# Linear attention with expert layers on one Trainium2 core: low parts on GpSimd, VectorE's work reordered, larger tiles within chunks, scores ahead of the states' products

## The chip, the core and the metric

The kernel runs on one core of one Trainium2 chip. The metric is the time of one execution in device microseconds (us). Five engines work side by side: TensorE (PE in the profile, with its weight loads shown apart as PEld), VectorE (DVE), ScalarE (ACT), GpSimd (POOL) and SyncE (SP, which here only issues transfers). Each runs its own list of instructions in order and waits for the others through semaphores.

## What is computed

Eight batches of 512 tokens with 128 features pass through one layer of linear attention with 16 heads, an FFN, and a mixture of 8 experts of which each token takes two. The part that the change touches is the attention:

```python
Q = _phi((x @ Wq)...)          # phi(a) = elu(a) + 1
K = _phi((x @ Wk)...)
V = (x @ Wv)...
S = jnp.cumsum(einsum('bhti,bhtj->bhtij', K, V), axis=2)
z = jnp.cumsum(K, axis=2)
num = einsum('bhti,bhtij->bhtj', Q, S)
den = jnp.maximum(einsum('bhti,bhti->bht', Q, z), EPS_DEN)
out = (num / den) @ Wo
x = x + out;  h = _layernorm(x, g2, b2);  x = x + gelu(h @ Wf1) @ Wf2
```

## The kernel before, in words

**Steps.** The outer loop is over the batches b (8), the inner one over pairs of heads p (8), 64 steps g = 8b + p. All engines have a function `step(b, p)` of their own (PE L639, ACT L981, DVE L1398), and the order of calls in it is the engine's order of work, written by hand. What batch b - 1 still needs (its FFN, its layernorms, its routing to experts) is spread over the steps of batch b: the transposes of the attention's result at p = 2, the second layernorm and the first FFN product at p = 3, gelu and the second product at p = 4, the residual sum at p = 5, the gate at p = 6, the choice of experts at p = 7 and p = 0. GpSimd has one list for a batch, `sequence(b)` (L1873). After the 64 steps follows a tail in which 39 tiles of rows go through the experts.

**Chunks.** The 512 tokens of a batch are 4 chunks of 128. Inside a chunk the result is scores times V (`columns`, L566, the products at L580), between chunks it is Q times a running state (`across`, L583, L595). `scores` (L599, L603) forms the scores of all four chunks and both heads, `mask` on DVE (L1361) clears what lies above the diagonal, `states` on DVE (L1386, L1388) sums the states of three chunks, `normalise` (L1372 to L1376) divides by the denominator. In the odd chunks the two halves of 64 tokens stand swapped (`ordered`, L490), so that half-width products of two chunks fill PE's array together: the scores run in tiles of 64 rows by 64 columns, four at a time.

**High and low parts.** Each long product is three products of high and low parts (`split3`, L458; L460, L461, L464). A low part is a difference, formed on DVE by `low` (L1216). For the attention's result this goes: `otr` (PE, L474) transposes it into bank F; `ot_high` (ACT, L947) rounds it to the high part oT_hi; `ot_low` (DVE, L1355) subtracts; `wo_acc` (PE) multiplies one step later. In four of eight steps `ot_high` first copies bank F to a tile o_raw, and the low part is then formed from that (`saved`, L300):

```python
return (g + 1) % PAIRS in (7, 0, 1, 4) and g + 1 < B * PAIRS
```

Where it does so, the scores of two steps later, which write bank F again, wait for that copy (ot_raw), otherwise for the low part (ot_lo).

**PE's order in a step.** `columns(g - 1)`, at p = 2 and p = 3 some transposes, `across(g - 1)`, `scores(g)`, `keys_t(g)` (L616), then `q_proj`, `k_proj` of the next step, `wo_acc(g - 2)`, `v_proj` (L486, after the mask) and `otr(g - 1)`. DVE runs `states(g - 1)`, `ot_low(g - 2)`, `normalise(g - 1)`, `mask(g)`, then layernorm work, then `q_phis` and `k_phis` of the next step (L1345), which wait for ACT's exponentials (`q_exps`, `k_exps`, L966 to L974).

Of the kernel before, what the change touches and what calls it, by code (L numbers as in the profile page):

```python
# [30 lines left out]
P = 128  # L31
# [33 lines left out]
def build(nc, x_d, ln1_g, ln1_b, wq_d, wk_d, wv_d, wo_d, ln2_g, ln2_b, wf1_d, wf2_d,  # L65
# [5 lines left out]
    with ExitStack() as ctx:  # L71
# [156 lines left out]
        def ps(name, n):  # L228
# [27 lines left out]
        q_phi, k_phi, a_msk, s_part, s_sb, o_den, o_sb, ot_lo = (  # L256
            sem(n) for n in ("q_phi", "k_phi", "a_msk", "s_part", "s_sb", "o_den", "o_sb", "ot_lo"))
# [42 lines left out]
        def saved(g):  # L300

            return (g + 1) % PAIRS in (7, 0, 1, 4) and g + 1 < B * PAIRS
# [154 lines left out]
        def _(pe):  # L457
# [107 lines left out]

            def columns(g):  # L566
# [9 lines left out]
                pe.wait_ge(a_msk, g + 1)  # L576
                for c in range(CH):
                    for h in range(2):
                        for rows in HEADS:
                            pe.matmul((bkG, bkH)[h][rows, blk(c, DV1)], am[h][:, c, rows],  # L580
                                      va[:, c, 2 * p + h, :], start=(c == 0), stop=False)

            def across(g):  # L583

                cur = g % 2
                for c in range(1, CH):
# [4 lines left out]
                    if c == 2 and g + 1 < B * PAIRS:  # L591
                        pe.wait_ge(v_sb, min(CH + g + 1, 2 * CH * B))
                    for n, rows in enumerate(HEADS):
                        for h, hs in enumerate(HEADS):
                            mm = pe.matmul((bkG, bkH)[h][rows, blk(c, DV1)], qT[cur][hs, blk(2 * c + n, DH)],  # L595
                                           state[hs, c - 1, :], start=False, stop=(c == CH - 1))
                mm.then_inc(o_mm, 1)

            def scores(g):  # L599
# [7 lines left out]
                for c in range(0, CH, 2):  # L607
# [4 lines left out]
                mm.then_inc(sc_mm, 1)  # L612
# [26 lines left out]
            def step(b, p):  # L639
# [4 lines left out]
                if g > 0:  # L644
# [4 lines left out]
                    if p == 3 and not last:  # L649
                        b_free(g - 1)  # L650
                        front_t(b + 1)
                    across(g - 1)

                if g == 0:
                    pe.wait_ge(k_phi, 1)
                if g > 1 and saved(g - 2):
                    pe.wait_ge(ot_raw, saves(g - 2))
                elif g > 1:
                    pe.wait_ge(ot_lo, g - 1)
                if p == 4 and not first:  # L660
                    pe.wait_ge(gelu_sb, b * NF)
                scores(g)
# [232 lines left out]
        def _(act):  # L895
# [3 lines left out]
            def y_copy(b):  # L899
                act.wait_ge(wo_mm, PAIRS * (b + 1))  # L900
                to, at = (a.rearrange("p (c m j) -> p c m j", m=2, j=P) for a in (colT, bkY[:, :]))
                copy(to[:, :, 0, :], at[:, :, 0, :])
                to, at = (a[:, :, 1, :].rearrange("p c (m j) -> p c m j", m=2) for a in (to, at))
                copy(to, at[:, :, ::-1, :]).then_inc(yT_sb, 1)
# [76 lines left out]
            def step(b, p):  # L981
# [3 lines left out]
                if not first:  # L985
                    if p == 4:
                        gelus(b - 1, range(NF), (bkA, bkB, bkE, bkF))
# [217 lines left out]
        def _(dve):  # L1205
# [23 lines left out]
            def ln_apply(k, out, src, i, each=False):  # L1229
                dve.wait_ge(ln_r[k], i + 1)  # L1230
                for c in range(CH):
# [13 lines left out]
            def front_apply(b):  # L1245
                ln_apply(0, lambda c: xln[:, c, :], xln, b, each=(b == 0))
# [151 lines left out]
            def step(b, p):  # L1398
# [7 lines left out]
                if g > 1 and p != 4:  # L1406
                    ot_low(g - 2)
                if not first:
                    if p == 0 and b > 1:
                        place(b - 2, bkC[:, (CH - 1) * P:CH * P])  # L1410
                    if p == 2:
                        residual1(b - 1, bkA)
# [8 lines left out]
                if g > 0:  # L1421
                    normalise(g - 1)
                mask(g)
# [12 lines left out]
                if not first:  # L1436
                    if p == 5:
                        residual2(b - 1, bkB)
# [13 lines left out]
                if p == 1 and not last:  # L1452
                    front_apply(b + 1)
# [518 lines left out]
```

## Time and profile before

| what | us |
|---|---|
| median of three runs (lowest, highest) | 669.75 (669.48, 670.12) |
| the profiled execution's own time | 669.67 |
| its span in the profile | 667.9 |
| PE busy, share of the span | 647.3, 97% |
| DVE busy | 529.4, 79% |
| ACT busy | 446.4, 67% |
| POOL busy | 250.3, 37% |

About 1.8 us of the execution lie outside the span. PE's records overlap one another, since matmuls are pipelined, so its 97% do not say that it never waits: waits of a few tenths of a microsecond hide in the overlap. They are read from the starts of its instructions and from the idle time of the weight loads. An f32 product leaves two records each of load and matmul, so 16 products are 32 records.

### The profile page before, as it was taken

How to read it: one execution, taken by the hardware profiler on the slowest of the kernel's cores; microseconds unless marked ns; L12 is line 12 of the kernel's file. 1: busy time of each engine (PE TensorE's matmuls, PEld its weight loads, DVE VectorE, ACT ScalarE, POOL GpSimd, SP SyncE). 2: the span in 40 equal slices, each digit the busy share in tenths (PEclk: the TensorE clock that was granted, in tenths of full speed). 3: DMA queues.
4: the chain of work that ended last, by engine and by line, in shares of the span. 5: the costliest groups of instructions: out<-in, count | busy, mean ns of one | idle time of the engine just before them, and what ended most of it. 6: DMA issues, size and time to landing. Idle time of an engine off the chain costs nothing.

```text
span 667.9 us, 23411 instructions
## 1 busy us (share of the span) xinstructions
PE 647.3 (97%) x9380; PEld 552.2 (83%) x9380; DVE 529.4 (79%) x1568; ACT 446.4 (67%) x888; POOL 250.3 (37%) x285
## 2 busy tenths in 40 slices
PE   7999999999999999999999999999989999999995
PEld 6788878888888888788888888887779999999983
DVE  6877888887898788888878987888888788566684
ACT  5766685679557766866785577577646666666656
POOL 6400014135114312340352143123305767766675
PEclk9999999999999999999999999999999999999999
DMA  7440010011101000100111010001041234354446
GB/s 221 147 89 2 3 34 18 18 35 34 33 12 58 18 19 19 50 18 18 34 35 34 12 38 6 18 20 34 2 114 35 74 102 130 105 152 137 148 147 193
DMA packets 46956, 40.30 MB, mean 60 GB/s; under 512 B 9153, under 2 KB 41537, under 8 KB 46849
## 3 DMA queue, kind: packets, MB, share of 16 engines
q1 hardware_dynamic: 37264, 25.78, 14.1%
q0 software_dynamic: 4784, 10.39, 4.6%
q10 hardware_dynamic: 4800, 2.62, 1.4%
q8 instruction: 76, 1.25, 0.8%
q14 instruction: 32, 0.25, 0.1%
HBM read 23.12 MB, written 15.66 MB: 58 GB/s over the span
## 4 chain that ended last, share of the span: by engine, by line
PE 70%; DVE 15%; ACT 9%; issue 2%; DMA 1%; POOL 1%; DVEq 0%; SPq 0%; ACTq 0%; POOLq 0%
PE banks_o L786 9%; PE banks_sc L603 5%; PE banks_o L580 5%; PE bank_u L616 4%; PE banks_o L595 3%; PE bank_q L460 3%; PE bank_q L464 3%; PE bank_q L461 3%; DVE work L1345 3%; PE bank_u L573 3%; PE bank_k L460 2%; PE banks_sc L474 2%; ACT work L974 2%; PE banks_sc L460 2%; PE bank_k L464 2%
## 5 line engine op out<-in xcount | busy, mean ns | idle before, releaser
L1804 POOL DMA_INDIRECT routed_rows<-routed,slot x64 | 63.1, 985 | 139.6 <-DVE slot L1341 104.7
L897 ACT ACTIVATE work<-bank_u 128x384 f32<-128x384 f32 x64 | 31.4, 491 | 71.9 <-PE bank_u L616 71.6
L1361 DVE TENSOR_TENSOR work<-banks_sc,causal 128x1024 f32<-128x1024 f32 x64 | 77.7, 1215 | 0.0
L786 PE MATMUL banks_o<-w,work 128*128 x624 | 76.2, 276 | 0.1
L786 PEld LDWEIGHTS banks_o<-w,work 128*128 128x128 f32 x624 | 73.0, 192 | 0.5 <-issue 0.3
L580 PE MATMUL banks_o<-v_aug,work 128*64 128x65 f32 x2048 | 70.7, 222 | 0.0
L580 PEld LDWEIGHTS banks_o<-v_aug,work 128*64 128x64 f32 x2048 | 65.3, 138 | 0.0
L1345 DVE SCALAR_TENSOR_TENSOR work<-bank_k,work 128x512 f32<-128x512 f32 x64 | 44.1, 689 | 21.0 <-ACT work L974 21.0
L1345 DVE SCALAR_TENSOR_TENSOR work<-bank_q,work 128x512 f32<-128x512 f32 x64 | 43.9, 686 | 18.8 <-ACT work L968 18.4
L603 PE MATMUL banks_sc<-work 64*64 64x128 f32 (+1 forms) x2048 | 55.4, 246 | 3.3 <-DVE oT_lo L1216 2.5
L1794 POOL TENSOR_TENSOR gT_lo<-work,gT_hi 128x512 fp32r<-128x512 f32 x28 | 37.2, 1348 | 50.4 <-DVE gT_hi L1275 50.4
L603 PEld LDWEIGHTS banks_sc<-work 64*64 64x64 f32 x2048 | 49.0, 134 | 6.0 <-DVE oT_lo L1216 3.9
L1907 POOL DMA_INDIRECT expert_results<-work,xg_more x40 | 40.6, 1016 | 19.2 <-issue 10.4
L966 ACT ACTIVATE work<-bank_q 128x512 f32<-128x512 f32 x64 | 38.4, 599 | 14.1 <-PE bank_q L464 13.7
L1907 POOL DMA_INDIRECT expert_results<-work x38 | 38.5, 1013 | 21.4 <-ACT work L1106 13.7
L1376 DVE TENSOR_TENSOR work<-banks_o,rden 128x512 f32<-128x512 f32 x64 | 44.3, 692 | 2.2
L968 ACT ACTIVATE work<-work 128x512 f32<-128x512 f32 x64 | 40.5, 633 | 2.0
L974 ACT ACTIVATE work<-work 128x512 f32<-128x512 f32 x64 | 40.4, 631 | 2.0
L1772 POOL TENSOR_SCALAR ve<-mv 128x4 f32<-128x4 f32 x24 | 4.7, 194 | 96.9 <-DVE mv L1226 96.6
L595 PE MATMUL banks_o<-state,work 64*64 64x65 f32 x1536 | 38.2, 227 | 1.3 <-DVE state L1386 1.3
L972 ACT ACTIVATE work<-bank_k 128x512 f32<-128x512 f32 x64 | 37.4, 584 | 3.1 <-PE bank_k L464 2.8
L474 PEld LDWEIGHTS banks_sc<-ident,work 128*128 128x128 f32 x256 | 31.9, 141 | 8.5
(336 smaller groups left out, 1825.9 us busy)
## 6 DMA issues: line engine op xcount, KB each, us to landing
work<-in_L_attn_x SPq DMA_DIRECT2D x16, 256.0 KB, 3.1
xg_more<-routed_rows SPq DMA_DIRECT2D x20, 132.0 KB, 2.3
work<-routed_rows SPq DMA_DIRECT2D x19, 132.0 KB, 2.3
stage<-in_L_ffn_w SPq DMA_DIRECT2D x8, 256.0 KB, 2.7
moe_input<-routed SPq DMA_DIRECT2D x8, 256.0 KB, 2.2
work<-moe_input ACTq DMA_DIRECT2D x8, 256.0 KB
v_aug<-expert_results SPq DMA_DIRECT2D x4, 512.0 KB, 6.3
out<-work SPq DMA_DIRECT2D x6, 256.0 KB, 4.3
```

Of the source, the lines that this page charges most:

```text
L460: pe.matmul(out, w[0][:, wcols], m[0][:, mcols], start=first, stop=False)
L474: mm = pe.transpose(out[:, blk(c)], src(c), ident[:, :])
L580: pe.matmul((bkG, bkH)[h][rows, blk(c, DV1)], am[h][:, c, rows], va[:, c, 2 * p + h, :], start=(c == 0), stop=False)
L595: mm = pe.matmul((bkG, bkH)[h][rows, blk(c, DV1)], qT[cur][hs, blk(2 * c + n, DH)], state[hs, c - 1, :], start=False, stop=(c == CH - 1))
L603: mm = pe.matmul((bkE, bkF)[h][HEADS[n], at], kT[g % 2][hs, blk(2 * c + n, DH)], qT[g % 2][hs, at], start=True, stop=True)
L786: mm = pe.matmul(Y[t % 2][:, blk(k)], hTe[t % 2][:, f, blk(k)], w2[:, bass.ds(e[t] * F + f * D, D)], start=(f == 0), stop=(f == NF - 1))
L974: act.activation(e_k, e_k, ACT.Exp, scale=-1.0).then_inc(k_exp, 1)
L1345: return dve.scalar_tensor_tensor(out=out, in0=pre[:, :], scalar=0.0, in1=e, op0=ALU.max, op1=ALU.add)
L1361: dve.tensor_tensor(am_all.rearrange("p (x m) s -> p x (m s)", m=2), sc_banks.rearrange("p (x s) -> p x s", s=2 * P), causal[:, :, :].rear ...
L1376: dve.tensor_tensor(on.rearrange("p c (h j) -> p h c j", h=2), o4[:, :, :, 0:DH], rden[:, :].rearrange("p (h c) -> p h c", h=2).unsqueeze( ...
L1804: pool.indirect_dma_start(rows_d, bass.IndirectOffsetOnAxis(slot[:, k, c:c + 1], 0), routed[:, c, k, :], None).then_inc(sct, 16)
L1907: pool.indirect_dma_start(res_d, bass.IndirectOffsetOnAxis(xg[n][:, k, D:D + 1].bitcast(U32), 0), yw[t % YRING][:, k, :], None).then_inc(r ...
```

## The change

- **Low parts.** `ot_high` now copies to o_raw in every step. From batch 1 on, four of eight low parts (needed at p = 5, 6, 7 and 0) are formed by GpSimd at four new places of `sequence`, the others stay on DVE. Scores wait for the copy alone, never for a low part.
- **DVE's order.** At p = 2 the first residual sum stands ahead of `ot_low`, at p = 5 the second one ahead of `mask`; the front layernorm at p = 1 is split round `q_phis`.
- **Tiles within chunks.** The 16 products at L580 become 8 and 4 products of 128 rows by 64 columns and 4 of 64 by 64 (after: L597, L603, L607). The halves land in other rows (`landing`), which `otr` puts right for the chunks 2 and 3, so that `y_copy` on ACT is one copy instead of two.
- **Scores in front.** Except at p = 2, 3 and 4, the scores of two chunks stand ahead of `across`, and those of the other two behind it.
- **FFN.** The second product of the first FFN layer goes to bank E and the third to bank B (before: B, then E), and gelu reads them in that order.

```diff
         def saved(g):
-            return (g + 1) % PAIRS in (7, 0, 1, 4) and g + 1 < B * PAIRS
+            return g + 1 < B * PAIRS
+        def by_pool(g):
+            return (g + 2) % PAIRS in (5, 6, 7, 0) and PAIRS <= g + 2 < B * PAIRS
+        def low_formed(g):
+            mine = by_pool(g)
+            return (ot_lo_pool if mine else ot_lo), sum(by_pool(n) == mine for n in range(g + 1))
...
             def otr(g):
                 pe.wait_ge(o_sb, g + 1)
-                turn(bkF, lambda c: on[:, c, :]).then_inc(ot_mm, 1)
+                for c in range(CH):
+                    at = bkF[:, blk(c)].rearrange("p (m j) -> p m j", m=2)
+                    mm = pe.transpose(at if c < CH // 2 else at[:, ::-1, :], on[:, c, :], ident[:, :])
+                mm.then_inc(ot_mm, 1)
             def wo_acc(g):
-                pe.wait_ge(ot_lo, g + 1)
+                pe.wait_ge(*low_formed(g))
...
+            def landing(c, n):
+                return HEADS[c // 2 if n == c % 2 else 1 - c // 2]
             def columns(g):
...
                 pe.wait_ge(a_msk, g + 1)
+                for cs in ((0, 2), (1, 3)):
+                    for h in range(2):
+                        for c in cs:
+                            pe.matmul((bkG, bkH)[h][landing(c, 1 - c % 2), blk(c, DV1)], am[h][:, c, HEADS[1 - c % 2]],
+                                      va[:, c, 2 * p + h, :], start=(cs == (0, 2)), stop=False)
+                for c in (0, 2, 1, 3):
+                    h = 1 - c % 2
+                    pe.matmul((bkG, bkH)[h][landing(c, c % 2), blk(c, DV1)], am[h][:, c, HEADS[c % 2]],
+                              va[:, c, 2 * p + h, :], start=False, stop=False)
                 for c in range(CH):
-                    for h in range(2):
-                        for rows in HEADS:
-                            pe.matmul((bkG, bkH)[h][rows, blk(c, DV1)], am[h][:, c, rows],
-                                      va[:, c, 2 * p + h, :], start=(c == 0), stop=False)
+                    h = c % 2
+                    pe.matmul((bkG, bkH)[h][landing(c, c % 2), blk(c, DV1)], am[h][HEADS[h], c, HEADS[h]],
+                              va[HEADS[h], c, 2 * p + h, :], start=False, stop=False)
...
+                behind_t = (p == 2 and not first) or (p == 3 and not last) or (p == 4 and not first)
+                if g > 0 and behind_t:
                     across(g - 1)
-                if g == 0:
-                    pe.wait_ge(k_phi, 1)
-                if g > 1 and saved(g - 2):
+                pe.wait_ge(k_phi, g + 1)
+                if g > 0:
+                    pe.wait_ge(v_sb, min(CH + g, 2 * CH * B))
+                if g > 1:
                     pe.wait_ge(ot_raw, saves(g - 2))
-                elif g > 1:
-                    pe.wait_ge(ot_lo, g - 1)
                 if p == 4 and not first:
                     pe.wait_ge(gelu_sb, b * NF)
-                scores(g)
+                if g > 0 and not behind_t:
+                    scores(g, (0,))
+                    across(g - 1)
+                    scores(g, (2,))
+                else:
+                    scores(g, (0, 2))
...
                     if p == 3:
                         a_free(g)
                         ffn1(b - 1, 0, bkA)
+                        pe.wait_ge(v_sb, CH + g + 1)
+                        ffn1(b - 1, 1, bkE)
                         b_free(g)
-                        ffn1(b - 1, 1, bkB)
-                        pe.wait_ge(v_sb, CH + g + 1)
-                        ffn1(b - 1, 2, bkE)
-                        pe.wait_ge(ot_lo, g)
+                        ffn1(b - 1, 2, bkB)
+                        pe.wait_ge(ot_raw, saves(g - 1))
                         ffn1(b - 1, 3, bkF)
...
+                if p == 2 and not first:
+                    residual1(b - 1, bkA)
-                if g > 1 and p != 4:
+                if g > 1 and p != 4 and not by_pool(g - 2):
                     ot_low(g - 2)
...
                 if g > 0:
                     normalise(g - 1)
+                if p == 5 and not first:
+                    residual2(b - 1, bkB)
                 mask(g)
...
+            def ot_low(g):
+                pool.wait_ge(ot_hi, g + 1)
+                pool.tensor_tensor(oT[1][:, :], o_raw[:, :], oT[0][:, :].bitcast(F32), ALU.subtract
+                                   ).then_inc(ot_lo_pool, 1)
```

How the orders move, at three places. **PE at p = 0 of a batch**, from the products of V with the keys (bank_u) to the scores (banks_sc); banks_o is the attention's result. Before:

```order
L573 MATMUL bank_u<-v_aug,work 64x65 x5
L580 MATMUL banks_o<-v_aug,work 64x65 [waits a_msk]
L580 MATMUL banks_o<-v_aug,work 64x65 x15
L595 MATMUL banks_o<-state,work 64x65 [waits s_part]
L595 MATMUL banks_o<-state,work 64x65 x3
L595 MATMUL banks_o<-state,work 64x65 [waits v_sb,s_part]
L603 MATMUL banks_sc<-work 64x128 [waits ot_raw]
L603 MATMUL banks_sc<-work 64x128 x3
L603 MATMUL banks_sc<-work 64x64 x4
```

And with the change:

```order
L590 MATMUL bank_u<-v_aug,work 64x65 x5
L597 MATMUL banks_o<-v_aug,work 64x65 [waits a_msk]
L597 MATMUL banks_o<-v_aug,work 64x65 x7
L603 MATMUL banks_o<-v_aug,work 64x65 x4
L607 MATMUL banks_o<-v_aug,work 64x65 x4
L628 MATMUL banks_sc<-work 64x128 [waits ot_raw,v_sb,k_phi]
L628 MATMUL banks_sc<-work 64x128 x3
L628 MATMUL banks_sc<-work 64x64 x4
L620 MATMUL banks_o<-state,work 64x65 [waits s_part]
L620 MATMUL banks_o<-state,work 64x65 x3
```

Half of the scores, with three waits, now stand between the products within chunks and the first product that needs a state.

**DVE at the start of p = 2**, from the states to the division; bank_q holds the transposed attention result there, and L1257 (L1287) is the residual sum. Before:

```order
L1386 COPY state<-bank_u 128x65 [waits u_mm]
L1388 TENSOR_TENSOR state<-bank_u,state 128x65 [waits s_part] x2
L1216 TENSOR_TENSOR oT_lo<-o_raw,oT_hi 128x512 [waits ot_hi]
L1257 TENSOR_TENSOR work<-bank_q,work 128x512 [waits ld_xres,yt_mm]
L1372 TENSOR_SCALAR den<-banks_o 128x8 [waits o_mm]
```

And with the change:

```order
L1416 COPY state<-bank_u 128x65 [waits u_mm]
L1418 TENSOR_TENSOR state<-bank_u,state 128x65 [waits s_part] x2
L1287 TENSOR_TENSOR work<-bank_q,work 128x512 [waits ld_xres,yt_mm]
L1246 TENSOR_TENSOR oT_lo<-o_raw,oT_hi 128x512 [waits ot_hi]
L1402 TENSOR_SCALAR den<-banks_o 128x8 [waits o_mm]
```

The sum that waits for PE's transposes now stands ahead of the low part that waits for ACT.

**ACT from the end of p = 3 to the gelus of p = 4**; v_aug is V, work<-bank_u the keys of the step. Before:

```order
L897 ACTIVATE v_aug<-banks_sc 128x8x64 [waits v_mm]
L897 ACTIVATE oT_hi<-banks_sc 128x512 [waits ot_mm]
L897 ACTIVATE work<-bank_u 128x384 [waits kt_mm]
L929 ACT_TABLE_LOAD
L929 ACTIVATE work<-bank_q 128x512 [waits ff1_mm]
```

And with the change:

```order
L930 ACTIVATE v_aug<-banks_sc 128x8x64 [waits v_mm]
L930 ACTIVATE o_raw<-banks_sc 128x512 [waits ot_mm]
L930 ACTIVATE oT_hi<-o_raw 128x512 [waits ot_raw]
L930 ACTIVATE work<-bank_u 128x384 [waits kt_mm]
L959 ACT_TABLE_LOAD
```

One copy more stands ahead of the table load and the four gelus.

## Rows read from the trace of the kernel before

**Rows 1.** Busy time by engine over one batch (stretch and its length, then PE, PEld, DVE, ACT, POOL)

```profile
205.56:267.08 61.52, 61.11 (x1025) 50.50 (x1021) 51.92 (x155) 42.97 (x77) 18.77 (x20) 1.00 0.09 28
```

**Rows 2.** Timeline of PE, start of a step p = 0: start, duration, line

```profile
251.25 0.57 PE L573 MATMUL bank_u<-v_aug,work 128*64 128x65 f32 x12
251.65 1.10 PE L580 MATMUL banks_o<-v_aug,work 128*64 128x65 f32 x32
252.68 0.58 PE L595 MATMUL banks_o<-state,work 64*64 64x65 f32 x24
253.08 0.85 PE L603 MATMUL banks_sc<-work 64*64 64x128 f32 x32
```

**Rows 3.** Waits of PE's weight loads, whole span: us in total, times, longest

```profile
PEld banks_sc L486 <- DVE work L1361: 4.3, 14, 0.4
PEld banks_sc L603 <- DVE oT_lo L1216: 3.9, 10, 0.4
PEld bank_k L460 <- DVE work L1279: 3.0, 7, 0.4
PEld bank_k L460 <- DVE work L1345: 2.9, 6, 0.5
PEld banks_o L595 <- DVE state L1386: 1.7, 3, 0.7
PEld bank_u L573 <- ACT work L897: 1.4, 1, 1.4
```

**Rows 4.** Timeline of PE at p = 4, p = 5, p = 6 and p = 7

```profile
222.41 0.87 PE L603 MATMUL banks_sc<-work 64*64 64x128 f32 x32
...
234.31 0.40 PE L464 MATMUL bank_y<-oT_lo,wo_hi 128*128 128x512 f32 x1
234.69 0.50 PE L460 MATMUL bank_k<-hT_hi,wk_hi 128*128 128x512 f32 x1
235.03 0.39 PE L461 MATMUL bank_k<-hT_hi,wk_lo 128*128 128x512 f32 x1
235.26 0.39 PE L464 MATMUL bank_k<-hT_lo,wk_hi 128*128 128x512 f32 x1
...
241.34 0.40 PE L460 MATMUL bank_y<-oT_hi,wo_hi 128*128 128x512 f32 x1
...
245.87 0.58 PE L595 MATMUL banks_o<-state,work 64*64 64x65 f32 x24
246.45 0.90 PE L603 MATMUL banks_sc<-work 64*64 64x128 f32 x32
```

**Rows 5.** Timeline of DVE, from the states of p = 2 to the layernorm of p = 3

```profile
204.95 0.69 DVE L1216 TENSOR_TENSOR oT_lo<-o_raw,oT_hi 128x512 fp32r<-128x512 f32 x1 [0.29 <-ACT oT_hi L897]
205.56 0.69 DVE L1257 TENSOR_TENSOR work<-bank_q,work 128x512 f32<-128x512 f32 x1
...
212.02 1.11 DVE L1232 TENSOR_SCALAR work<-work,mv,rstd 128x128 f32<-128x128 f32 x4
```

**Rows 6.** Timeline of ACT at p = 3 and p = 4, at p = 5, and where it saves o_raw (p = 0)

```profile
217.88 0.59 ACT L897 ACTIVATE oT_hi<-banks_sc 128x512 fp32r<-128x512 f32 x1
218.36 0.50 ACT L897 ACTIVATE work<-bank_u 128x384 f32<-128x384 f32 x1
...
221.14 1.10 ACT L929 ACTIVATE work<-banks_sc 128x512 f32<-128x512 f32 x2
...
237.33 0.59 ACT L897 ACTIVATE oT_hi<-banks_sc 128x512 fp32r<-128x512 f32 x1
...
257.96 0.59 ACT L897 ACTIVATE o_raw<-banks_sc 128x512 f32<-128x512 f32 x1
258.59 0.63 ACT L897 ACTIVATE oT_hi<-o_raw 128x512 fp32r<-128x512 f32 x1
```

**Rows 7.** Groups by line and shape, whole span: subtractions on POOL and DVE (busy, mean ns)

```profile
L1794 POOL TENSOR_TENSOR gT_lo<-work,gT_hi 128x512 fp32r<-128x512 f32 x28 | 37.2, 1348 | 50.4 <-DVE gT_hi L1275 50.4
L1216 DVE TENSOR_TENSOR w_lo<-stage,w_hi 128x512 fp32r<-128x512 f32 x8 | 8.0, 1003 | 0.0
```

More of the change, by code:

```diff
@@ L254, in build @@
             sem(n) for n in ("q_relu", "q_exp", "k_relu", "k_exp", "v_sb", "kt_sb", "ot_raw", "ot_hi", "yT_sb"))
[L256 to L257 removed]
+        q_phi, k_phi, a_msk, s_part, s_sb, o_den, o_sb, ot_lo, ot_lo_pool = (
+            sem(n) for n in ("q_phi", "k_phi", "a_msk", "s_part", "s_sb", "o_den", "o_sb", "ot_lo", "ot_lo_pool"))
         ln_st, ln_mv, ln_ve, ln_r, ln_x = ([sem(f"{a}{n}") for n in range(3)]
@@ L590, in across, with scores @@
                         pe.wait_ge(s_sb, g + 1)
-                    if c == 2 and g + 1 < B * PAIRS:
-                        pe.wait_ge(v_sb, min(CH + g + 1, 2 * CH * B))
-                    for n, rows in enumerate(HEADS):
+                    for n in range(2):
                         for h, hs in enumerate(HEADS):
-                            mm = pe.matmul((bkG, bkH)[h][rows, blk(c, DV1)], qT[cur][hs, blk(2 * c + n, DH)],
+                            mm = pe.matmul((bkG, bkH)[h][landing(c, n), blk(c, DV1)], qT[cur][hs, blk(2 * c + n, DH)],
                                            state[hs, c - 1, :], start=False, stop=(c == CH - 1))
                 mm.then_inc(o_mm, 1)
-            def scores(g):
+            def scores(g, pairs):
                 def part(c, n, queries):
@@ L605, in part @@
                     return mm
-                for c in range(0, CH, 2):
+                for c in pairs:
                     part(c, 0, slice(0, P))
@@ L611, in scores @@
                     mm = part(c + 1, 0, LOW)
-                mm.then_inc(sc_mm, 1)
+                if pairs[-1] == CH - 2:
+                    mm.then_inc(sc_mm, 1)
             def keys_t(g):
@@ L900, in y_copy @@
                 act.wait_ge(wo_mm, PAIRS * (b + 1))
[L901 to L904, printed above, removed]
+                copy(colT, bkY[:, :]).then_inc(yT_sb, 1)
             def front_scale(b, reuse):
@@ L986, in step @@
                     if p == 4:
-                        gelus(b - 1, range(NF), (bkA, bkB, bkE, bkF))
+                        gelus(b - 1, range(NF), (bkA, bkE, bkB, bkF))
                         exp_table()
@@ L1227, in ln_stats, with ln_apply @@
                 ins.then_inc(ln_mv[k], 1)
-            def ln_apply(k, out, src, i, each=False):
+            def ln_apply(k, out, src, i, each=False, chunks=range(CH)):
                 dve.wait_ge(ln_r[k], i + 1)
-                for c in range(CH):
+                for c in chunks:
                     ins = dve.tensor_scalar(out(c), src[:, c, :], mv[k][:, c, 0:1], rstd[k][:, c:c + 1],
@@ L1243, in front_stats, with front_apply @@
                 ln_stats(0, xln, b)
-            def front_apply(b):
-                ln_apply(0, lambda c: xln[:, c, :], xln, b, each=(b == 0))
+            def front_apply(b, chunks=range(CH)):
+                ln_apply(0, lambda c: xln[:, c, :], xln, b, each=(b == 0), chunks=chunks)
             def front_low(b, par):
@@ L1452, in step @@
                 if p == 1 and not last:
-                    front_apply(b + 1)
+                    front_apply(b + 1, (0, 1))
                 if nxt:
                     q_phis(g + 1, (g + 1) % 2)
+                if p == 1 and not last:
+                    front_apply(b + 1, (2, 3))
                 if p == 3 and not first:
@@ L1877, in paced @@
                         scatter_chunk(b - 2, c)
+                if b > 0:
+                    ot_low(b * PAIRS - 2)
                 paced(0)
```

7 lines of the change are left out of this document (4 added, 3 removed).

## The prediction

> **What bounds the kernel now.** I read the busy times by batch first, then PE's timeline of one batch, then its waits, then the timelines of DVE and ACT at the places that PE waits for. One of the alike batches takes 61.52 us, and PE has a record running in 61.11 of them [rows 1]; the other engines have 10 us or more to spare over the batch. So PE sets the pace, and two things can shorten a batch: less work on PE, and the short waits that its overlapping records hide. The wait view shows them: weight loads held by the mask 14 times, by low parts 10 times, by the second residual sum 7 times, by k's phi in the FFN 6 times, 14.1 us together [rows 3]. A wait for long does not cost its whole length, since a weight load runs ahead of its product. At p = 5 k_proj starts 0.38 us after the product before it (234.31 to 234.69) and its own successor 0.34 later, where plain products follow each other by 0.23 (235.03 to 235.26) [rows 4]: a loss of 0.25, against 0.43 in the wait view [rows 3]. I take 0.17 off each wait between long products and nothing off the waits of the scores, which follow short ones.
>
> PE is not the bound all through. From the low part of p = 2 (204.95, after a wait of 0.29 for ACT) to the layernorm of p = 3 (212.02) DVE has work without a gap [rows 5], and the transposes of p = 3 wait for its end. From there ACT takes over: its last two gelus end at 222.24 (221.14 + 1.10) [rows 6], and the scores of p = 4, which write their banks, start at 222.41 [rows 4]. ACT is thus 0.17 from being the bound there; I count 0.1, since a signal takes part of it.
>
> **The change, part by part**, always for one batch from the scores of p = 4 to the next such scores.
>
> *Tiles within chunks.* The 32 records of L580 take 1.03 us from start to start (251.65 to 252.68), 32 ns each, two tiles at a time; the 24 records of L595, four tiles at a time, take 0.40, 17 ns each [rows 2]. The change makes 24 records of the first kind and 8 of the second: 0.77 + 0.14 = 0.91, so 0.12 less a step. The new pairs have mates from different chunks, with different data streaming through them; L573, whose mates differ in both operands as well, takes 0.40 for 12, 33 ns each [rows 2], so I expect them to pair as before. Bounds: 0 (quads no faster than pairs) and 0.25 (half of all the records at 17 ns). The number of changes of tile size in a step stays. It counts in the five steps in which PE is last, p = 5, 6, 7, 0 and 1: 0.60.
>
> *Scores without the low part, and in front.* At p = 6 the scores wait 0.39 for a low part (3.9 over 10 [rows 3]); with o_raw always saved they wait for ACT's copy only, which is done earlier by a whole low part. At p = 7 the scores start 0.58 after the 24 records of L595 (245.87 to 246.45 [rows 4]), where 0.40 is plain: 0.18. Together 0.57. Half of the scores is 0.4 us of work (32 records in 0.85 [rows 2]) between the products within chunks and the first state, which covers what the shorter products take away from DVE's time for the states. The moved wait for V's copy and for phi of k ahead of the scores had ended by then in all of these steps, and nothing stands behind it that DVE or ACT need sooner.
>
> *Second residual sum ahead of the mask* (p = 5): 0.25, as above. The mask then comes 0.6 later (a sum as long as L1257, 205.56 to the next, with 0.69 [rows 5]), under k_proj and the product before it, which hide it with about 0.1 to spare. If that is gone, v_proj waits.
>
> *First residual sum ahead of the low part* (p = 2): PE's transposes are done when the states are, so DVE's unbroken stretch starts without its 0.29 of waiting [rows 5]: 0.29 for all up to the layernorm of p = 3. The low part that now follows is wanted only two products later.
>
> *Low parts on GpSimd* take 0.6 us off DVE at p = 5, 6, 7 and 0. At p = 0 that lets the mask come before v_proj, which waits 0.3 in the mean of 14 (4.3 us [rows 3]); I take 0.20 for p = 0 and nothing more for p = 2. On GpSimd such a subtraction takes 1.35 [rows 7]. Tightest is p = 6: before, ACT forms the high part at 237.33 and wo_acc wants the low part at 241.34 [rows 4, 6], 4.0 later. PE's gains in between (0.12 twice, 0.39) leave 3.4; the copy, the high part and GpSimd's subtraction need 0.63 + 0.63 + 1.35 = 2.6. It fits with 0.8 to spare, and the other three steps have more. What stands behind it in GpSimd's list (a root for a layernorm, the copy of the routed rows, the scatters) waits for later events anyway.
>
> There the Trainium skill speaks against the change: its GPSIMD Engine Reference, Key points, says that GpSimd shares its SBUF interfaces with VectorE and contends with VectorE instructions that have two SBUF inputs. The trace agrees in that w_lo, a subtraction on DVE that runs beside GpSimd's, takes 1.00 in the mean, where oT_lo from o_raw takes 0.69 [rows 5, 7]. By the sum this costs nothing, since at the four places DVE has operations that read one operand from PSUM or a layernorm; by the rule at its worst, with GpSimd's time doubled to 2.7, it is the third rival.
>
> *The extra copies on ACT* at p = 2, 3, 5 and 6. At p = 2, 5 and 6 ACT idles afterwards, or its next work waits for PE. At p = 3 the copy stands ahead of the keys' copy, the table load and the gelus, which fill ACT without a gap. Before, the high part holds ACT for 0.48 (217.88 to 218.36); with the saving it is 0.63 for the copy (257.96 to 258.59) and between 0.48 and 0.63 for the high part [rows 6]: 0.63 to 0.78 more, I take 0.70, and 0.60 after the 0.1 of slack. This is a loss, and it swallows what PE saves at p = 2, 3 and 4: its shorter products, and the reordered FFN products, which give 0.31 (2.9 over 6, less 0.17 [rows 3]).
>
> The single y_copy, the split layernorm at p = 1 and the reversed transposes: nothing, each under a wait for PE or for ACT's exponentials of its own size.
>
> **The sum** for a batch: 0.60 + 0.57 + 0.25 + 0.29 + 0.20 - 0.60 = 1.31. Six such spans lie between the scores of p = 4 in batch 1 and in batch 7: 7.9. Before them: p = 5 and 6 of batch 0 give 0.12 + 0.39 each, four plain steps 0.12 each, one of the two waits of L595 for a state in batch 0 0.4 (1.7 over 3 [rows 3]; the other one only moves to the mask), batch 1's p = 2 0.29, and the copy of p = 3 costs 0.60 twice, in batch 0 because L573 already waits 1.4 for ACT there [rows 3]: 1.0. After them: p = 5 with 0.37, p = 6 with 0.12 + 0.39 and 0.5 for the third wait for a state: 1.4; the tail only moves. Together 10.3. The profiled execution took 669.67, which gives **659.4 us**; the median of the runs is 0.08 above that execution, less than I can tell.
>
> **Rivals.**
> 1. *The copies on ACT do not bind.* If ACT has more room than the timeline shows, the 0.60 is not lost and PE's savings at p = 3 and 4 count, 0.12 twice and 0.31: 1.15 more in seven batches, 651.4. Against it: its rows before the gelus follow one another without a gap [rows 6]. Chance 0.12.
> 2. *DVE becomes the bound at p = 5, 7 and 0.* The states' products end 0.4 later against the step, so the division and the mask do too, and at p = 5 the mask has the residual sum ahead of it. If v_proj then waits for the mask, 0.25, 0.18, 0.20 and three times 0.12 go, 1.0 a batch at the worst, 666; with two thirds of it, 664.7. For it: v_proj waits for the mask already [rows 3]. Against it: 0.6 of low part leaves DVE in each of these steps. Chance 0.16.
> 3. *GpSimd's low part comes late at p = 6.* At 2.7 us it overruns the 0.8 by 0.6, in seven batches 4.2: 663.6. Chance 0.06.
> 4. *Slower: the new mates do not run together.* If two tiles fed from different chunks take turns, each of the 24 records costs up to twice 32 ns, 1.55 + 0.14 against 1.03, 0.66 a step and 42 us in 64 steps, some 697 with the other gains kept. It turns the sign once a record of the 24 takes 42 ns: then the step has lost 0.11, 7 us in all, against the 5.7 that the rest gains and 1.3 of doubt. Against it stands L573 [rows 2]. Chance 0.04.
> 5. *Gains and the copies cancel*: ACT also holds the scores at p = 6 and 7, which now wait for its copy right after the products within chunks. At 0.6 twice a batch the sum is about nothing. Chance 0.05.
>
> **The numbers.** A measurement of this kernel tells about 0.2% (1.3 us) from no change. The forecast, with its bounds (copy 0.63 to 0.78, tiles 0 to 0.25), has 0.57 and alone spans 654 to 664; the range takes in rivals 1 to 3: 651 to 665, with some 0.13 left out. Faster: forecast and rivals 1 to 3, less what in rival 2 is worse than its price, 0.88. Within 0.2%: 0.06. Slower: rival 4 and accidents, 0.06.
>
> **What would show it.** Right: from the products within chunks to the next kind of record 0.91 instead of 1.03; no wait of the scores for a low part, and at p = 4 a new one of about 0.8 to 1.0 for gelu; k_proj without its wait for the residual sum; a batch of 60.2 instead of 61.5. Wrong: scores of p = 4 that follow the states' products by 0.4 (rival 1), v_proj waiting for the mask at p = 5 or 0 (rival 2), wo_acc waiting for POOL (rival 3), products within chunks of more than 1.03 (rival 4).

## The result and the profile after

The change makes the kernel **slower**: 672.98 us (672.17 to 674.11, median of 8 runs) against 670.43 (669.48 to 671.52) for the kernel before in the same session, a ratio of 1.0035 with a 95% interval of 1.0025 to 1.0045. The prediction was 659.4, faster with a chance of 0.88, in a range of 651 to 665: wrong in sign and outside its range.

The span after is 670.9 us; PE is busy for 636.5 of it (95%), DVE for 526.4, ACT for 466.6, POOL for 290.0. One alike batch, as [rows 1] (window, length, then PE, PEld, DVE, ACT, POOL):

```profile
205.30:267.33 62.03, 59.89 (x1021) 49.49 (x1025) 51.53 (x149) 45.43 (x81) 24.16 (x24) 1.00 0.09 28
```

PE works 1.22 less per batch, and the batch is 0.51 longer: PE now waits. Where, the lengths of the steps tell, each from the first weight load of the products for the states (bank_u, 12 records) to the next such load on PEld's timeline, in an alike batch. "Predicted" is before less the terms that the prediction named for the step; the last two columns are experiments told below.

| step | before | predicted | after | narrow_low | pool_timed |
|---|---|---|---|---|---|
| p = 5 | 7.03 | 6.66 | 6.73 | 6.73 | 6.72 |
| p = 6 | 7.71 | 7.20 | **8.07** | 7.11 | 7.33 |
| p = 7 | 6.82 | 6.52 | **7.11** | 6.69 | 6.69 |
| p = 0 | 6.55 | 6.23 | 6.30 | 6.21 | 6.20 |
| p = 1 | 6.31 | 6.19 | 6.20 | 6.20 | 6.21 |
| p = 2 to 4 | 27.09 | 27.40 | 27.62 | 27.63 | 26.96 |
| batch | 61.51 | 60.20 | 62.03 | 60.57 | 60.11 |

Three of six places came out within 0.07. The loss sits at p = 6 (0.87 more than predicted) and p = 7 (0.59), with 0.22 at p = 2 to 4.

What happens at p = 6 and 7 is seen when the timelines of GpSimd, VectorE and PE of the changed kernel are laid side by side (start, duration; in brackets the idle time before and what ended it). First p = 6, then p = 7, then p = 0:

```profile
239.36 1.27 POOL L1832 TENSOR_TENSOR oT_lo<-o_raw,oT_hi 128x512 fp32r<-128x512 f32 x1 [0.46 <-ACT oT_hi L930]
239.11 2.12 DVE L1262 TENSOR_SCALAR routed<-work,mv,rstd 128x128 f32<-128x128 f32 x4
241.28 0.66 PE L483 MATMUL bank_k<-ident,routed 128*128 128x128 f32 x4 [0.75 <-DVE routed L1262]
...
247.05 1.28 POOL L1832 TENSOR_TENSOR oT_lo<-o_raw,oT_hi 128x512 fp32r<-128x512 f32 x1 [5.09 <-ACT oT_hi L930]
247.29 1.09 DVE L1328 TENSOR_TENSOR lg<-lg,lmax 128x32 f32<-128x32 f32 x1
250.60 0.19 PEld L495 LDWEIGHTS banks_sc<-wv_hi,hT_hi 128*128 128x128 f32 x1 [0.33 <-DVE work L1391]
...
253.47 1.27 POOL L1832 TENSOR_TENSOR oT_lo<-o_raw,oT_hi 128x512 fp32r<-128x512 f32 x1 [5.14 <-ACT oT_hi L930]
254.20 0.57 DVE L1361 CAST routed<-dest 128x8 uint32<-128x8 f32 x1
```

At all three places a VectorE operation that works from SBUF alone does not end before GpSimd's subtraction has (not every such operation is held: see the last section). At p = 7 GpSimd runs from 247.05 to 248.33, and a subtraction of 128x32 that took 0.19 before takes 1.09 and ends at 248.38. At p = 0 GpSimd ends at 254.74 and the cast of 128x8 at 254.77. At p = 6 GpSimd stands in the middle of the four operations of the layernorm, which end at 241.23, where their plain 1.11 [rows 5] would have ended at 240.22, and PE's transposes of the routed rows wait 0.75 for them. In the kernel before, the groups of the same three operations of VectorE were these (count, then busy time and mean ns):

```profile
L1232 DVE TENSOR_SCALAR routed<-work,mv,rstd 128x128 f32<-128x128 f32 x32 | 9.0, 346 | 1.3 <-POOL rstd L1775 1.3
L1298 DVE TENSOR_TENSOR lg<-lg,lmax 128x32 f32<-128x32 f32 x8 | 1.5, 192 | 0.3
L1331 DVE CAST routed<-dest 128x8 uint32<-128x8 f32 x8 | 1.3, 165 | 0.0
```

The waits of PE's weight loads over the whole span show the same (us, times, longest), beside the wait of PE for the gelus at p = 4:

```profile
PEld banks_sc L495 <- DVE work L1391: 7.1, 26, 0.6
PEld bank_k L483 <- DVE routed L1262: 6.9, 7, 1.0
...
PE banks_sc L628 <- ACT work L959: 5.2, 7, 0.8
```

The scores' wait for low parts (3.9 in [rows 3]) is gone, as is k_proj's for the residual sum. In their place stand the transposes of the routed rows, with up to 1.0 each, and v_proj waits for the mask 26 times, not 14.

At p = 4 ACT's timeline carries the extra copy, and the scores stand behind the last gelu, as predicted:

```profile
218.28 0.59 ACT L930 ACTIVATE o_raw<-banks_sc 128x512 f32<-128x512 f32 x1
218.90 0.63 ACT L930 ACTIVATE oT_hi<-o_raw 128x512 fp32r<-128x512 f32 x1
219.44 0.47 ACT L930 ACTIVATE work<-bank_u 128x384 f32<-128x384 f32 x1
...
222.68 0.62 ACT L959 ACTIVATE work<-banks_sc 128x512 f32<-128x512 f32 x1
223.43 0.90 PE L628 MATMUL banks_sc<-work 64*64 64x128 f32 x32 [0.80 <-ACT work L959]
```

### The profile page after: what moved, and what is told of

It is laid out like the page before. It is cut to its first block, busy times and chain, and to the rows that moved or that the text cites. A ratio compares the mean times of both kernels' runs of the same rounds, so it can differ in the third digit from the quotient of the medians.

```text
span 670.9 us, 23435 instructions
## 1 busy us (share of the span) xinstructions
PE 636.5 (95%) x9380; PEld 544.0 (81%) x9380; DVE 526.4 (78%) x1540; ACT 466.6 (70%) x912; POOL 290.0 (43%) x313
## 4 chain that ended last, share of the span: by engine, by line
PE 59%; DVE 23%; ACT 12%; issue 3%; DMA 2%; POOL 1%; DVEq 0%; ACTq 0%; SPq 0%; POOLq 0%
PE banks_o L819 10%; PE banks_sc L628 4%; DVE work L1391 4%; DVE work L1375 3%; PE bank_u L590 3%; PE bank_u L642 2%; PE banks_o L597 2%; PE bank_q L469 2%; ACT work L959 2%; PE banks_sc L517 2%; PE bank_q L473 2%; PE bank_q L470 2%; DVE routed L1262 2%; DVE stats L1251 2%; PE banks_sc L469 2%
## 5 line engine op out<-in xcount | busy, mean ns | idle before, releaser
L1832 POOL TENSOR_TENSOR oT_lo<-o_raw,oT_hi 128x512 fp32r<-128x512 f32 x28 | 36.1, 1288 | 87.6 <-ACT oT_hi L930 87.5
L628 PE MATMUL banks_sc<-work 64*64 64x128 f32 (+1 forms) x2048 | 62.5, 245 | 7.4 <-ACT work L959 5.2
L628 PEld LDWEIGHTS banks_sc<-work 64*64 64x64 f32 x2048 | 53.2, 134 | 9.0 <-issue 7.7
L930 ACT ACTIVATE oT_hi<-o_raw 128x512 fp32r<-128x512 f32 x63 | 39.7, 631 | 2.0
L597 PE MATMUL banks_o<-v_aug,work 128*64 128x65 f32 x1024 | 40.9, 221 | 0.0
L590 PEld LDWEIGHTS bank_u<-v_aug,work 128*64 128x64 f32 x768 | 27.7, 137 | 13.4 <-issue 11.2
```

The costliest lines, as they stand in the source:

```text
L590: mm = pe.matmul(bkC[hs, blk(c, DV1)], ktok[:, c, hs], va[:, c, 2 * p + h, :], start=True, stop=True)
L597: pe.matmul((bkG, bkH)[h][landing(c, 1 - c % 2), blk(c, DV1)], am[h][:, c, HEADS[1 - c % 2]], va[:, c, 2 * p + h, :], start=(cs == (0, 2)) ...
L628: mm = pe.matmul((bkE, bkF)[h][HEADS[n], at], kT[g % 2][hs, blk(2 * c + n, DH)], qT[g % 2][hs, at], start=True, stop=True)
L930: return act.activation(out, src, ACT.Copy)
```

## The experiments

**Theory 1**: GpSimd's subtraction holds up VectorE operations that work from SBUF alone (layernorm, the logits' subtraction, the cast) until it ends, and the copy at p = 3 holds up the gelus. **Theory 2** takes different forms: the new order, the extra waits or the tiles cause the long steps, or VectorE slows whatever it does beside GpSimd. Each ratio is to the kernel before, with its 95% interval.

### Low parts back on VectorE: dve_low

```diff
-            return (g + 2) % PAIRS in (5, 6, 7, 0) and PAIRS <= g + 2 < B * PAIRS
+            return False
```

(and GpSimd's four calls of `ot_low` go.)

> All low parts on DVE again, at their old place; everything else as changed. Theory 1: GpSimd's subtraction holds up DVE's operations that work from SBUF alone (layernorm of p = 6: 2.12 us for four where 1.11 is plain; the subtraction of the maxima at p = 7: 1.09 for 0.19). Then those durations go back to 1.1 and 0.19, but 0.6 us of low part stands ahead of them again, so a batch goes from 62.0 to about 61.5 and the time to 669 to 670. Theory 2: the extra copies on ACT are the whole loss and GpSimd is innocent: a batch stays at 62.0 or more, 673 or above.

Measured: 671.81 us, 1.0022 [1.0013, 1.0031], a batch of 61.95 (p = 6 7.90, p = 7 6.97, p = 0 6.54). By the groups of VectorE's instructions (count, then busy time and mean ns) layernorm and logits are back at their durations of before:

```profile
L1262 DVE TENSOR_SCALAR routed<-work,mv,rstd 128x128 f32<-128x128 f32 x32 | 9.1, 346 | 1.3 <-POOL rstd L1808 1.3
L1328 DVE TENSOR_TENSOR lg<-lg,lmax 128x32 f32<-128x32 f32 x8 | 1.5, 192 | 0.3
```

The durations agree with theory 1, but the time lies 1.8 above its range and below that of theory 2. The low part again stands ahead of the layernorm at p = 6 and of the logits at p = 7, and its 0.6 there costs nearly as much as GpSimd's hold. So this run alone does not decide; narrow_low and pool_timed below change the hold and leave VectorE's order alone.

### The copy at p = 3 undone: no_copy_p3

```diff
-            return g + 1 < B * PAIRS
+            return g + 1 < B * PAIRS and g % PAIRS != 2
```

(and the two waits of PE on that copy become waits for the low part.)

> The copy to o_raw at p = 3 is left out, the high and low part there come from the bank as before; everything else as changed. Theory 1: only the wait of the scores of p = 4 for the gelus shrinks, by 0.6 to 0.7 a batch in seven batches and in batch 0: 668 to 669; the late layernorm at p = 6 and the late logits at p = 7 stay (2.1 and 1.1 us). Theory 2: with the critical copy gone the change shows its gain: under 664.

Measured: 667.27 us, 0.9954 [0.9940, 0.9967]. p = 4 falls from 10.03 to 9.31 and p = 3 of batch 0 from 8.84 to 8.19, and p = 5 to 1 stay as they were. p = 2 to 4 together fall from 27.62 to 26.95: the copy costs 0.67 a batch. The time is 0.7 below theory 1's range and well above theory 2's bound.

### Both, with VectorE's low parts behind layernorm and logits: dve_late_no_copy

```diff
+                behind = not first and p in (6, 7, 0)
-                if g > 1 and p != 4 and not by_pool(g - 2):
+                if g > 1 and p != 4 and not behind and not by_pool(g - 2):
                     ot_low(g - 2)
...
+                if behind and not by_pool(g - 2):
+                    ot_low(g - 2)
                 if g > 0:
                     normalise(g - 1)
```

> Both of the above, and at p = 6, 7 and 0 DVE forms the low part behind the layernorm, the logits and the placing, ahead of the division. Theory 1: neither collision nor copy is left, about 1.9 us a batch less than the change: 659 to 662, faster than both kernels by over 1%. Theory 2: as no_copy_p3 or slower by DVE's 0.6 in three steps: 664 to 670.

Measured: 662.77 us, 0.9886 [0.9871, 0.9901]: 0.8 above theory 1's range and below theory 2's, and faster than both kernels. p = 6 takes 7.35, p = 7 6.81, p = 0 6.55 (there the mask, with 0.6 of low part ahead of it, is late again).

### The kernel before with idle subtractions on GpSimd: before_pool_extra

```diff
+            def extra(g):
+                if extras[0]:
+                    pool.wait_ge(ex_done, extras[0])
+                extras[0] += 1
+                pool.wait_ge(ot_hi, g + 1)
+                pool.tensor_tensor(xg_more[:, 0:T], wk[0][:, 0:T].bitcast(F32), wk[1][:, 0:T].bitcast(F32), ALU.subtract
+                                   ).then_inc(ex_done, 1)
```

(called at the four places of `sequence` in batches 1 to 6; nobody reads the result.)

> The kernel before, with an extra subtraction on GpSimd of tiles that nobody waits for, at the four places of the change, in batches 1 to 6. It adds work to GpSimd alone. Theory 1: DVE's layernorm at p = 6 and its operations at p = 7 and p = 0 stretch where they meet it, 0.5 to 1.0 us a batch: 674 to 677. Theory 2: GpSimd has 40 us of idle time a batch, nobody waits for the result: no change, within 1 us of the kernel before.

Measured: 676.43 us, 1.0085 [1.0071, 1.0099]. Work that nobody waits for costs 6 us. Most of it falls on p = 0 (7.50 instead of 6.55), 0.13 on p = 6 (7.84) and nothing on p = 7 (6.81), where GpSimd is done before the logits' subtraction begins. At p = 0 the cast ahead of PE's next work takes 793 ns in the mean, 165 before (VectorE's groups), and PE waits for what stands behind it.

```profile
L1331 DVE CAST routed<-dest 128x8 uint32<-128x8 f32 x8 | 6.3, 793 | 0.0
```

The wait, among those of PE's weight loads:

```profile
PEld bank_u L616 <- DVE base L1333: 4.4, 5, 0.9
```

Theory 2's form here, no change, falls: the order, the tiles and the waits are those of before, and the hold costs time all the same.

### The same places, a short subtraction: narrow_low

The changed kernel; GpSimd's subtractions are cut to 8 of the 512 columns, so the other 504 columns of these low parts are not formed.

```diff
-                pool.tensor_tensor(oT[1][:, :], o_raw[:, :], oT[0][:, :].bitcast(F32), ALU.subtract
+                pool.tensor_tensor(oT[1][:, 0:8], o_raw[:, 0:8], oT[0][:, 0:8].bitcast(F32), ALU.subtract
```

> The changed kernel, but each of GpSimd's 28 subtractions covers 8 of the 512 columns (the other columns of those low parts are left as they were, so the attention's products take stale low parts there); places, waits and signals stay. Theory 1 (GpSimd's subtraction stops VectorE's SBUF-only work for as long as it runs): p = 6 falls from 8.07 to 7.2 to 7.4, p = 7 from 7.11 to 6.5 to 6.8, p = 0 stays at 6.2 to 6.3, a batch takes 60.6 or a little more, 662 to 664 us. Theory 2 (the scores in front, the tiles or the extra waits cause the long p = 6 and p = 7): 672 to 673, p = 6 stays at 8.0. p = 4 stays at 10.0 by either.

Measured: 663.00 us, 0.9896 [0.9879, 0.9912], 10.0 below the change. With GpSimd at 216 ns the layernorm is back at 346:

```profile
L1262 DVE TENSOR_SCALAR routed<-work,mv,rstd 128x128 f32<-128x128 f32 x32 | 9.0, 346 | 1.3 <-POOL rstd L1808 1.3
...
L1832 POOL TENSOR_TENSOR oT_lo<-o_raw,oT_hi 128x8 fp32r<-128x8 f32 x28 | 6.0, 216 | 94.2 <-ACT oT_hi L930 94.2
```

Same order, same waits, same signals; only the length of GpSimd's instruction differs. p = 6 loses 0.96, more than forecast, and p = 7 0.42; a batch loses 1.46 in all, seven batches 10.2. This shows theory 1 as the cause of the long p = 6 and p = 7. What is left at p = 7, 0.17 over the prediction, goes with a new wait, that of the products for the ranks on the choice of experts:

```profile
247.44 0.18 PE L568 MATMUL bank_u<-chosen,before 128*128 128x40 bf16 x1 [0.22 <-DVE chosen L1353]
```

### GpSimd's low part at p = 0 alone: pool_p0

```diff
-            return (g + 2) % PAIRS in (5, 6, 7, 0) and PAIRS <= g + 2 < B * PAIRS
+            return (g + 2) % PAIRS == 0 and PAIRS <= g + 2 < B * PAIRS
```

on dve_late_no_copy.

> The version with late low parts on VectorE and no copy at p = 3 (662.8), but with the low part of p = 0 alone given back to GpSimd. Theory 1: at p = 0 the subtraction meets only the cast of 0.16 us, which has room, and takes 0.6 off VectorE ahead of the mask, so p = 0 falls from 6.55 to 6.30 and a batch from 60.58 to 60.33: 660.5 to 661.5. Theory 2 (any of GpSimd's subtractions costs more than it saves): 663 or more.

Measured: 662.69 us, 0.9886 [0.9869, 0.9902], no gain, and p = 0 at 6.60. My forecast took p = 0 over from the changed kernel, where the cast began 0.73 after GpSimd's subtraction and took 0.57. Here p = 7 is shorter and GpSimd starts later against VectorE: the cast begins 0.44 after GpSimd's start, takes 0.87, and again ends 0.03 after GpSimd:

```profile
248.81 1.28 POOL L1837 TENSOR_TENSOR oT_lo<-o_raw,oT_hi 128x512 fp32r<-128x512 f32 x1 [11.45 <-ACT oT_hi L932]
...
249.25 0.87 DVE L1363 CAST routed<-dest 128x8 uint32<-128x8 f32 x1
```

The size of the forecast failed and the mechanism held: how long an operation is held depends on where in GpSimd's run it begins.

### The order of the larger tiles: pool_p0_order

```diff
-                for c in (0, 2, 1, 3):
+                for c in (2, 0, 3, 1):
```

> As pool_p0, but the four products behind the first eight within chunks go in the order of chunks 2, 0, 3, 1 instead of 0, 2, 1, 3. In the changed kernel these eight records take 0.335 us (42 ns each) against 29 ns for the sixteen ahead of them. Theory A: the first of the four lands in the same half of the array as the last of the eight, so two that should run together follow one another; with the new order they take 0.24, a step 0.1 less, a batch 0.5 less: 4 us below pool_p0, about 657. Theory B (the time belongs to the change of tile size behind them): within 1 us of pool_p0.

Measured: 662.98 us, 0.9889 [0.9872, 0.9905], no difference from pool_p0. The order of halves is not what makes these eight records longer (42 ns each against 29 for those ahead of them). Whether the change of tile size behind them does was not shown.

### All scores behind the states' products: scores_behind

```diff
+                behind_t = True
                 if g > 0 and behind_t:
                     across(g - 1)
```

on pool_p0.

> As pool_p0, but all the scores stand behind the products with the state in every step, as before the change. Theory A (as predicted, half of the scores covers VectorE's time for the states): 0.1 to 0.3 more in p = 5, 6, 7, 0 and 1, 4 to 12 us above pool_p0, with waits of the state's products for VectorE. Theory B (the states are there anyway once the products within chunks end): within 1 us of pool_p0.

Measured: 663.73 us, 0.9896 [0.9880, 0.9913], and the batch is that of pool_p0 (60.77 and 60.67 in batches 2 and 3, against 60.76 and 60.69). The median is 1.0 above pool_p0, at the edge of what theory B allows and far from theory A's 4 to 12: in an alike batch the scores in front are worth nothing. The state's products wait for VectorE three times, 1.7 us in all, as before [rows 3].

### The tiles alone: tiles_only

The kernel before with the change's `landing`, `columns`, `otr`, `y_copy` and the rows in `across`.

> The kernel before with the larger tiles within chunks alone (with their landing rows, the transposes and the single y_copy that belong to them); scores, low parts and VectorE's order as before. By the trace of the changed kernel (0.96 in place of 1.03, 0.07 a step) at p = 5, 6, 7, 0 and 1: 0.35 a batch, about 667.5 us. By the prediction (0.12 a step): 665.5. If the state's products then wait for VectorE: 670.

Measured: 668.49 us, 0.9976 [0.9967, 0.9985], between the first two forecasts and the third. The timeline of PE at p = 1:

```profile
256.78 0.57 PE L581 MATMUL bank_u<-v_aug,work 128*64 128x65 f32 x12
257.18 0.64 PE L588 MATMUL banks_o<-v_aug,work 128*64 128x65 f32 x16
257.65 0.40 PE L594 MATMUL banks_o<-v_aug,work 128*64 128x65 f32 x8
257.98 0.34 PE L598 MATMUL banks_o<-v_aug,work 64*64 64x65 f32 x8
258.15 0.53 PE L613 MATMUL banks_o<-state,work 64*64 64x65 f32 x24
258.50 0.85 PE L621 MATMUL banks_sc<-work 64*64 64x128 f32 x32
```

From L588 to L613 0.97 pass (1.03 in [rows 2]), from L613 to the scores 0.35 (0.40): 0.11 together. Steps p = 1 and p = 5 are shorter by just that (0.11, 0.12). At p = 6, 7 and 0 nothing is gained (7.71, 6.81, 6.54): the scores now wait for a low part 17 times, 5.7 us in all, and v_proj for the mask 4.9 (10 times, 3.9 and 4.3 in [rows 3]).

### The hold cut into four: quarters

```diff
-                pool.tensor_tensor(oT[1][:, :], o_raw[:, :], oT[0][:, :].bitcast(F32), ALU.subtract
-                                   ).then_inc(ot_lo_pool, 1)
+                for c in range(CH):
+                    ins = pool.tensor_tensor(oT[1][:, c * P:(c + 1) * P], o_raw[:, c * P:(c + 1) * P],
+                                             oT[0][:, c * P:(c + 1) * P].bitcast(F32), ALU.subtract)
+                ins.then_inc(ot_lo_pool, 1)
```

> The changed kernel with GpSimd's subtraction cut into four of 128 columns each. Theory 1a (each instruction of GpSimd stops VectorE until that instruction ends): the logits' subtraction takes 0.2 to 0.55 in place of 1.09, p = 7 is 0.3 or more shorter than 7.11, p = 6 at most a little shorter than 8.07; 667 to 671 us. Theory 1b (VectorE stays stopped while GpSimd has more of the kind to do): 672 to 674, the logits' subtraction at 1.0 or more.

Measured: 668.01 us, 0.9966 [0.9956, 0.9977]; p = 7 at 6.69, p = 6 at 7.60 (more of a gain than forecast), p = 0 at 6.50. The time and the logits' 267 ns are as by theory 1a: VectorE is held by one instruction of GpSimd at a time. The four pieces last longer together, though (1.70 instead of 1.27), and at p = 0, which is 0.20 longer than in the changed kernel, they catch two more operations of the slots (L1364 387 ns and L1367 370 in the mean, 210 and 160 there).

```profile
L1833 POOL TENSOR_TENSOR oT_lo<-o_raw,oT_hi 128x128 fp32r<-128x128 f32 x112 | 48.2, 463 | 84.1 <-ACT oT_hi L930 84.0
...
L1328 DVE TENSOR_TENSOR lg<-lg,lmax 128x32 f32<-128x32 f32 x8 | 2.1, 267 | 0.3
```

### GpSimd's low parts where VectorE reads PSUM: pool_timed

```diff
+                if b > 1:
+                    pool.wait_ge(rt_sb, b - 1)
                 if b > 0:
                     ot_low(b * PAIRS - 2)
...
+                    pool.wait_ge(ln_x[2], b)
                     ot_low(b * PAIRS + 4)
                     duplicate(b - 1)
+                    pool.wait_ge(lg_st, 2 * b)
                     ot_low(b * PAIRS + 5)
```

on no_copy_p3.

> The changed kernel without the copy at p = 3, with all its low parts on GpSimd as in the change, but at p = 6 GpSimd also waits for the end of norm3's four operations, at p = 7 for the subtraction of the logits' maximum, at p = 0 for the last cast of the slots; after these VectorE works from PSUM (division, mask). Theory 1 (only VectorE operations from SBUF alone are stopped): p = 6 at 7.1 to 7.3, p = 7 at 6.7, p = 0 at 6.2, p = 4 at 9.3, a batch of 59.9, 657 to 659 us, the best so far. Theory 2 (GpSimd's subtraction slows any work of VectorE, or comes too late for wo_acc): p = 6 over 7.5, division or mask longer than 0.69 or 1.21, 662 or more.

Measured: **659.60 us**, 0.9839 [0.9827, 0.9852], the best version: 13 us below the change with the same arithmetic; 5.7 of them are the copy (no_copy_p3), 7.7 the new waits of GpSimd. GpSimd's subtractions take as long as ever (1300 ns), and VectorE's division and mask beside them take no longer than before (691 and 1212 ns in the mean); the logits' subtraction is at 192. That speaks against the form of theory 2 by which any work of VectorE is slowed. The groups:

```profile
L1330 DVE TENSOR_TENSOR lg<-lg,lmax 128x32 f32<-128x32 f32 x8 | 1.5, 192 | 0.3
...
L1834 POOL TENSOR_TENSOR oT_lo<-o_raw,oT_hi 128x512 fp32r<-128x512 f32 x28 | 36.4, 1300 | 95.3 <-DVE slot L1373 35.4 <-DVE lg L1330 32.5 <-ACT oT_hi L932 17.8
```

The time lies 0.6 over the upper end of what theory 1 expected, the batch at 60.11 instead of 59.9: at p = 6 wo_acc now waits for the later low part, the wait of the third rival, as the waits of PE's weight loads show:

```profile
PEld bank_y L469 <- POOL oT_lo L1834: 3.6, 8, 0.7
```

## Why the prediction was wrong

**The step that failed is "Low parts on GpSimd"**, and in it the sentence that "by the sum this costs nothing, since at the four places DVE has operations that read one operand from PSUM or a layernorm". A layernorm is the case that is held, not one that is spared; and at p = 7 and p = 0 the logits' subtraction and the cast, both from SBUF alone, stand between the PSUM readers. It cost 10.0 us (narrow_low) of the 13.6 by which the change missed the forecast (672.98 less 659.4). That DVE could be made to wait was a term that the sum put at nothing. The deadline that I did work out there, wo_acc at p = 6, did not bind in the changed kernel: no such wait is among its long ones.

The row to see it by was in the trace of before, and I read its mean instead of its place. These are the timelines of GpSimd and VectorE of the kernel before, at p = 4:

```profile
225.36 2.67 POOL L1794 TENSOR_TENSOR gT_lo<-work,gT_hi 128x512 fp32r<-128x512 f32 x2 [0.37 <-DVE gT_hi L1275]
...
227.54 1.03 DVE L1216 TENSOR_TENSOR w_lo<-stage,w_hi 128x512 fp32r<-128x512 f32 x1
```

GpSimd ends at 228.03, and w_lo at 228.57, a little less than its plain 0.6 to 0.7 later. Seven of the eight w_lo meet GpSimd so and take 1.01 to 1.09; the first, at 45.0 with GpSimd idle, took 0.68. So the mean of 1.00 [rows 7] does not tell of a subtraction that ran slower throughout: most of it seems to run only once GpSimd has ended. A mean that mixes a wait with plain work reads as mild contention. The Trainium skill states the hold outright, in SBUF — State Buffer, "SBUF: two separate sides": the port pair that the two engines share is an exclusive lock and no split of bandwidth, held for a whole instruction while the other side blocks; on VectorE's side it names operations in a two-port mode or with two SBUF inputs. The trace agrees in that the division and the mask, which read PSUM, are spared (0.69 and 1.21 in pool_timed), and in that the logits' subtraction and the cast end 0.05 and 0.03 after GpSimd's instruction. The prediction weighed only the line of the Trainium skill's GPSIMD Engine Reference, which speaks of contention, and priced it as a doubling of GpSimd's own time. By the lock, what had to be priced was the time that VectorE's operations lose.

**The copy at p = 3**: the mechanism as predicted, with the wait of the scores for gelu (0.80); its size 0.67 against 0.60. From the start of its first instruction to the keys' copy ACT is held 1.16 (218.28 to 219.44) instead of 0.48, 0.68 more, and all but 0.01 of that shows: the slack of 0.1 that I counted as usable was not there. The gain of 0.29 expected at p = 2 and 3 without the copy came to 0.14 (27.09 to 26.95); what takes the rest was not tried.

**Tiles within chunks**: 0.12 a step predicted, 0.11 to 0.12 measured where PE is last, but by another split than worked out: 0.06 to 0.07 within chunks, since eight of the pair records take 42 ns and not 32, and 0.04 to 0.05 from the products that follow. That it counts in five steps held only together with the other edits; alone it counts in two.

**Scores without the low part, and in front**: their removal from behind the low part came as predicted. At p = 6 the stretch from bank_u to the transposes of the keys fell by 0.59, 3.08 to 2.49 (0.12 + 0.39 predicted). Standing in front is worth nothing (scores_behind).

**Second residual sum ahead of the mask**: p = 5 gained 0.30 of 0.37. The 0.1 of cover for the mask was not there: v_proj waits 0.25 for it at p = 5, the wait of the second rival, but at a small part of its price. **GpSimd's low part at p = 0**: 0.25 of 0.32 in the change, in spite of the held cast.

**Outside of the six spans** 2.4 was expected; narrow_low gains 1.5 there (670.22, the median of before beside it, less 663.00, less six times 0.95 for the batches).

**The rivals.** None forecast what happened. The third had the right engine and the wrong victim, and the fourth, the one that ends slower, looked to the tiles, which gain in every step where PE is last. Two of their prices do not follow from their own terms: with two thirds of the 6.6 between 659.4 and 666, rival 2 comes to 663.8 and not 664.7, and rival 4, 42 more and 5.7 less than 669.7, to some 706 and not 697. Neither time came into play.

## What to carry to other kernels

Before work moves to GpSimd, list what VectorE does from SBUF alone in the time that GpSimd will run, and who waits for it: a layernorm, a subtraction of two SBUF tiles and a cast could not end here before GpSimd's instruction did, however short they are by themselves. Then let GpSimd begin, by a wait, behind the last such operation that someone waits for, where VectorE turns to PSUM. Cutting GpSimd's instruction into pieces gave half as much here (a batch of 61.32, from 62.03). The same four subtractions of a batch cost 1.46 us where they fell (62.03 less 60.57) and 0.21 in their new place (60.11 against 60.57 less 0.67 for the copy). And where a group's mean in a trace is longer than plain, look at single instructions on the timeline beside the other engine before calling it contention.

## What was not expected of the hardware

The hold goes both ways. In the changed kernel VectorE's low part at p = 2 (205.91 to 206.59) is running when GpSimd's doubling of the residual sum begins (L1815, 206.15 to 207.75). That group took 1292 ns in the mean before; now it takes 0.27 more. In before_pool_extra the subtraction of GpSimd at p = 0 begins at 255.81, inside such a low part (255.73 to 256.41), and takes 1.75 instead of 1.30; the cast behind is then held for 1.17, until GpSimd ends. The group in the changed kernel:

```profile
L1815 POOL TENSOR_TENSOR work<-work 128x512 f32<-128x512 f32 x8 | 12.5, 1558 | 37.5 <-DVE work L1287 37.5
```

Not every operation from SBUF is held: the maximum of the logits (L1326) took 0.19 within GpSimd's run at p = 7, and the four statistics of the layernorm at p = 5 took 0.87 beside one, as they do without.
